# A sandwich block in FP32: second mix and divisions moved ahead of pair 8, two buffers for x2's parts, the residual x in its own buffer

**Profile.** How to read it: one execution, slowest core, us unless ns; L and a number is a source line. 1 busy time by engine, 2 the same in 40 slices (tenths; PEclk the granted TensorE clock), 3 DMA queues, 4 the chain that set the end, 5 groups by cost and what they waited for, 6 DMA issues and landing times.

```text
span 260.4 us, 6105 instructions
## 1 busy us (share of the span) xinstructions
PE 239.0 (92%) x2323; PEld 160.9 (62%) x2323; DVE 183.6 (71%) x482; ACT 131.8 (51%) x213; POOL 126.8 (49%) x141
## 2 busy tenths in 40 slices
PE   5999789978999999999988999999999979998990
PEld 2456558545676666566756675666675656877870
DVE  6278977789986738999976479999855753343316
ACT  2376537454773596249627774199244733233220
POOL 4341801104644784273357863623666438568552
PEclk9999999999999999999999999999999999999997
DMA  6951494115650604342567133433662016624101
GB/s 137 215 91 24 103 194 99 27 33 130 212 187 6 198 5 101 117 107 67 150 177 209 35 75 94 135 74 96 182 181 85 3 38 197 208 94 125 36 0 42
DMA packets 39023, 27.93 MB, mean 107 GB/s; under 512 B 17706, under 2 KB 30546, under 8 KB 38994
## 3 DMA queue, kind: packets, MB, share of 16 engines
q1 hardware_dynamic: 38418, 27.22, 39.5%
q0 software_dynamic: 144, 0.26, 0.6%
q10 hardware_dynamic: 432, 0.07, 0.2%
HBM read 22.72 MB, written 1.31 MB: 92 GB/s over the span
## 4 chain that ended last, share of the span: by engine, by line
PE 52%; SPq 15%; DVE 13%; ACT 5%; POOL 5%; issue 5%; DMA 3%; DVEq 0%; POOLq 0%; ACTq 0%
PE y_ps L1261 9%; SPq L338 8%; SPq L356 4%; PE y_ps L1055 3%; PE gate_ps L1215 3%; PE gate_ps L1216 3%; PE gate_ps L1217 3%; SPq L330 3%; PE score_ps L1055 3%; PE score_ps L1238 2%; DVE pair_sb L919 2%; PE y_ps L1238 2%; PE work_b L1170 2%; DMA route_wide<-route_dram 2%; PE work_a L1170 2%
## 5 line engine op out<-in xcount | busy, mean ns | idle before, releaser
L478 POOL TENSOR_TENSOR pair_sb<-pair_sb,route_wide 128x512 f32<-128x512 f32 x64 | 81.8, 1285 | 80.0 <-DMA route_wide<-route_dram 36.0
L676 ACT ACTIVATE pair_sb<-gate_ps 128x512 f32<-128x512 f32 x58 | 34.6, 596 | 62.3 <-PE gate_ps L1217 61.9
L1261 PE MATMUL y_ps<-pair_sb,down_t 128*128 128x512 f32 x96 | 50.7, 609 | 0.0
L1215 PE MATMUL gate_ps<-x_hi,gu_hi 128*128 128x512 f32 x58 | 37.7, 651 | 1.3 <-ACT pair_sb L676 0.9
L919 DVE TENSOR_TENSOR pair_sb<-pair_sb,up_even 128x512 f32<-128x512 f32 x32 | 21.9, 683 | 22.9 <-ACT pair_sb L676 13.0
L919 DVE TENSOR_TENSOR pair_sb<-pair_sb,up_odd 128x512 f32<-128x512 f32 x32 | 21.9, 684 | 22.1 <-ACT pair_sb L676 10.1
L1216 PE MATMUL gate_ps<-x_hi,gu_lo 128*128 128x512 f32 x58 | 22.9, 395 | 0.0
L1217 PE MATMUL gate_ps<-x_lo,gu_hi 128*128 128x512 f32 x58 | 22.9, 394 | 0.0
L846 DVE STREAM_TRANSPOSE probs_t<-probs 128x1024 f32<-128x1024 f32 x16 | 19.1, 1225 | 0.4 <-ACT probs L642 0.4
L1215 PEld LDWEIGHTS gate_ps<-x_hi,gu_hi 128*128 128x128 f32 x58 | 11.0, 190 | 12.3 <-issue 10.0
L835 DVE TENSOR_REDUCE row_max<-score_ps 128x8 f32<-128x512 f32 x28 | 17.9, 680 | 0.7 <-PE score_ps L1112 0.7
(11 more groups left out here) (239 smaller groups left out, 479.2 us busy)
## 6 DMA issues: line engine op xcount, KB each, us to landing
route_wide<-route_dram SPq DMA_DIRECT2D x128, 128.0 KB, 3.0
qk_parts<-qk_split SPq DMA_DIRECT2D x36, 68.0 KB, 2.1
heads_out<-in_L_attn_x SPq DMA_DIRECT2D x4, 256.0 KB, 3.3
pair_sb<-in_L_ffn_gate_up_proj SPq DMA_DIRECT2D x4, 256.0 KB, 5.4
route_wide<-in_L_ffn_gate_up_proj SPq DMA_DIRECT2D x4, 256.0 KB, 4.4
v_own<-v_rows SPq DMA_DIRECT2D x48, 18.0 KB, 1.9
x_sb<-in_L_attn_x SPq DMA_DIRECT2D x3, 256.0 KB, 3.7
out<-tail_sb SPq DMA_DIRECT2D x3, 256.0 KB, 2.4
```

The lines of the kernel that those rows point to most:

```text
L478: pool.tensor_tensor(hidden[:, p % HB, :], gated[:, n % GB, :], route_wide[:, n % RING, :], ALU.mult).then_inc(hidden_ready, 1)
L676: act.activation(silu_sb[:, p % 2, :], gate_bank(e, p), ACT.Silu).then_inc(silu_ready, 1)
L1215: pe.matmul(ps, w_hi, a_hi, start=start, stop=False)
L1261: pe.matmul(y_ps[:], down_t[:, p, :], hidden[:, p % HB, :], start=(p == 0), stop=(p == PAIRS - 1)).then_inc(down_done, 1)
```

**Timings so far.**

- time, median of 3 runs: 261.9 us (261.27 to 264.4)
- profiled execution: 262.18 us, span 260.4 us
- granted TensorE clock: 0.994
- PE busy: 239.0 us (92%)
- DVE busy: 183.6 us (71%)
- ACT busy: 131.8 us (51%)
- POOL busy: 126.8 us (49%)
- time of DMA packets of the largest queue: 39.5% of 16 engines' span

**Task.**

```python
x = x + layernorm(attention(layernorm(x)))     # 16 heads of 8, keys within +-16 of the query
x = x + layernorm(ffn(layernorm(x)))

def ffn(x):                                    # 40 experts, 32 with weights, 8 that return x itself
    scores = softmax(x @ classifier_weight.T)
    topk_idx = top_k(scores + bias, 6)
    w = scores[topk_idx] * 2.5                 # zero for the experts that are not taken
    out = x * w[:, 32:].sum(-1)
    for e in range(32):                        # every token goes through every expert
        gate, up = split(x @ Wgu[e].T)         # 64 wide each
        out += w[:, e] * ((silu(gate) * up) @ Wd[e].T)
    return out
```

**Modification.** In a step that has both a late sequence and a b, TensorE issues the second mix ahead of the gate products of pair 8 instead of behind its up products, and VectorE makes both divisions ahead of pair 8's product of gate and up. x2_hi and x2_lo get two buffers in turn, and their computation moves from slot -1 to slot -2, which on VectorE is from behind weigh_experts to ahead of it; ScalarE's write of x2_hi waits for the up products of the sequence before the last instead of the last. The x that is loaded again for the residual gets a buffer of its own instead of heads_out's, and its load is issued one slot earlier and waits for an earlier signal. The diff takes out no product: the seven unread ones on work_a in the third mixed step (`keep_clock(work_a[:], 7)`) stand in both kernels. Two of the moves do nothing in the first step, where there is no late sequence.

```diff
--- before.py
+++ after.py
@@ -155,10 +155,11 @@
         probs_t = sb("probs_t", [P, 2, HG, HALF * KW])
         denom_inv = sb("denom_inv", [P, 2, HT * HEADS])
         heads_out, heads_t = sb("heads_out", [P, TILES, P]), sb("heads_t", [P, S])
-        x_again = x_second = heads_out
+        x_second = heads_out
+        x_again = sb("x_again", [P, TILES, P])
         x2, x2_t = sb("x2", [P, TILES, P]), heads_t
         xn = x2
-        x2_hi, x2_lo = sb("x2_hi", [P, S], F32R), sb("x2_lo", [P, S], F32R)
+        x2_hi, x2_lo = sb("x2_hi", [P, 2, S], F32R), sb("x2_lo", [P, 2, S], F32R)
         r_max, r_sum, r_inv, zero_w = (sb(n, [P, TILES]) for n in ("r_max", "r_sum", "r_inv", "zero_w"))
         r_shift, r_exp, r_score, r_scaled, r_weight = (
             sb(n, [P, TILES, EXPERTS]) for n in ("r_shift", "r_exp", "r_score", "r_scaled", "r_weight"))
@@ -254,14 +255,14 @@
         TURNED_DVE = {(-8, 2): range(0, 4), (-5, 0): range(8, 12)}
 
 
-        SP_AT = dict(x_again=-7, parts=-3, values=(0, 1, 2, 3), values_second=(-6, -5, -4, -3), x=4, store=-6)
-        PE_AT = dict(values_second=(-6, 2), mix_second=(-8, 2), turn_heads=(-7, 2), project=(-6, 0), turn_xn=(-6, 2), queries_keys=(-5, 1),
+        SP_AT = dict(x_again=-8, parts=-3, values=(0, 1, 2, 3), values_second=(-6, -5, -4, -3), x=4, store=-6)
+        PE_AT = dict(values_second=(-6, 2), mix_second=(-8, 0), turn_heads=(-7, 2), project=(-6, 0), turn_xn=(-6, 2), queries_keys=(-5, 1),
                      turn_x2=(-3, 0), logits=(-3, 1), values=(-1, 0), turn_route=(-1, 2),
                      scores=((1, 1), (2, 2), (3, 2), (4, 2)), turn_y=(6, 0), mix_first=(7, 1))
         ACT_AT = dict(values_second=(-5, 0), take_heads=(-7, 1), first_norm=(-7, 2), take_xn=(-6, 2), queries=(-5, 2), second_norm=(-4, 0), keys=(-4, 1),
                       take_x2=(-3, 0), route_exp=(-2, 0), values=(-1, 0), take_route=(-1, 2), take_y=(4, 0),
                       exps=((3, 1), (4, 0), (6, 0), (6, 0)), tail_norm=(-8, 2))
-        DVE_AT = dict(divide=(-8, 2), first_statistics=(-8, 2), attention_statistics=(-6, 0), add_attention=(-5, 0),
+        DVE_AT = dict(divide=(-8, 0), first_statistics=(-8, 2), attention_statistics=(-6, 0), add_attention=(-5, 0),
                       route_shift=(-3, 1), route_scores=(-2, 0), find_top=(-2, 0),
                       weigh_experts=(-1, 0), queries_01=(-1, 1), queries_23=(0, 1),
                       shifts=((1, 1), (2, 2), (3, 2), (5, 0)), queries_01_second=(-5, 2), queries_23_second=(-1, 1), tail_statistics=(6, 2), tail_moments=(7, 2), last_statistics=(6, 0),
@@ -357,7 +358,7 @@
                                  rows[half, p:p + 1].partition_broadcast(INNER)).then_inc(route_in[n % RING], 16)
 
             def load_x_again(a):
-                sp.wait_ge(heads_turned, a + 1)
+                at_least(sp, x1_var_ready, a)
                 sp.dma_start(x_again[:],
                              x[bass.ds(a, 1)].rearrange("a (j p) h -> p (a j) h", p=P)).then_inc(x_again_in, 16)
 
@@ -661,8 +662,8 @@
 
             def high_x2(b):
                 act.wait_ge(x2_t_ready, b + 1)
-                at_least(act, up_done, b * PAIRS)
-                act.activation(x2_hi[:], x2_t[:], ACT.Copy).then_inc(x2_hi_ready, 1)
+                at_least(act, up_done, (b - 1) * PAIRS)
+                act.activation(x2_hi[:, b % 2], x2_t[:], ACT.Copy).then_inc(x2_hi_ready, 1)
 
             def take_route(b):
                 act.wait_ge(route_turned, b + 1)
@@ -724,7 +725,7 @@
                             e, p = pair_of(slot, late, early)
                             if e is not None:
                                 silu(e, p)
-                            if b is not None and slot == (-1 if late is not None else -3):
+                            if b is not None and slot == (-2 if late is not None else -3):
                                 high_x2(b)
                         if front is not None and at == ACT_AT["first_norm"]:
                             first_norm(a)
@@ -909,7 +910,7 @@
 
             def low_x2(s):
                 dve.wait_ge(x2_hi_ready, s + 1)
-                dve.tensor_tensor(x2_lo[:], x2_t[:], x2_hi[:].bitcast(F32), ALU.subtract).then_inc(x2_lo_ready, 1)
+                dve.tensor_tensor(x2_lo[:, s % 2], x2_t[:], x2_hi[:, s % 2].bitcast(F32), ALU.subtract).then_inc(x2_lo_ready, 1)
 
             def gate_up(e, p):
                 n = e * PAIRS + p
@@ -1226,10 +1227,10 @@
                         pe.wait_ge(shifted_ready, 2 * NSTAGE * (e + 2))
                 else:
                     at_least(pe, silu_ready, n - 1 if e < LAST and p in (6, 8) else n)
-                three_products(gate_bank(e, p), gu_hi[:, p, 0, :], gu_lo[:, p, 0, :], x2_hi[:], x2_lo[:],
+                three_products(gate_bank(e, p), gu_hi[:, p, 0, :], gu_lo[:, p, 0, :], x2_hi[:, e % 2], x2_lo[:, e % 2],
                                True, True).then_inc(gate_done, 1)
                 at_least(pe, gated_ready, n - 1)
-                three_products(up_ps[p % 2][:], gu_hi[:, p, 1, :], gu_lo[:, p, 1, :], x2_hi[:], x2_lo[:],
+                three_products(up_ps[p % 2][:], gu_hi[:, p, 1, :], gu_lo[:, p, 1, :], x2_hi[:, e % 2], x2_lo[:, e % 2],
                                True, True).then_inc(up_done, 1)
 
             def last_down(p, half):
@@ -1311,6 +1312,8 @@
                     for phase in range(3):
                         at = slot, phase
                         e, p = pair_of(slot, late, early)
+                        if late is not None and b is not None and at == PE_AT["mix_second"]:
+                            mix_values(b, 1)
                         if e is not None and phase == 1:
                             gate_and_up(e, p)
                         if late is None and b is not None and at == (0, 1):
@@ -1318,7 +1321,7 @@
                         if b is not None and at == ((0, 1) if late is None else PE_AT["turn_route"]):
                             turn_route(b, a)
                         if b is not None:
-                            if at == PE_AT["mix_second"]:
+                            if late is None and at == (-8, 0):
                                 mix_values(b, 1)
                             if at == PE_AT["turn_heads"]:
                                 turn_heads(b)
```

**After the run.** Change in run time: +1.4%.

| | before | changed |
|---|---|---|
| time, median | 261.92 us | 265.08 us |
| ratio, 95% interval | | 1.0135 (1.0104 to 1.0167) |
| profiled execution | 262.18 us, span 260.4 us | 267.77 us, span 266.0 us |
| granted TensorE clock in it | 0.994 | 0.979 |

The kernel became slower by 1.35%, which is 3.5 us (3.2 us between the medians); 262.6 us had been forecast, with a range up to 264.4. The profiled execution of the changed kernel is the longest of its 15 (267.77 us), so its rows show the effects at a larger size than the median has them.

A forecast was written before the change was run, and what follows sets the result against it. TensorE was taken to bound the kernel, with only its idle time changing. 261.9 - 0.75 + 1.8 = 262.95 us, put at 262.6 us because part of the r_weight delay may be absorbed; range 260.7 to 264.4 us.

The forecast's parts named there:

- The stops inside the second mix: TensorE stops with no releaser inside the second mix, 1.6 us over three times; might vanish or grow, counted as zero.
- TensorE bounds the kernel: Whole kernel: TensorE busy 92% of the span at clock 0.994; no products removed, so only its idle time can change.
- The earlier divisions: VectorE's divisions around the second mix: turning the heads did not wait for their results, so moving them releases nothing.
- x2_lo ahead of r_weight: VectorE's 0.68 us product for x2_lo now precedes r_weight, delaying it some 0.6 us, three times: +1.8 us.
- the two buffers: x2's two buffers let a sequence's first gate products start earlier: 0.25 us a step gained, 0.75 us in all.
- The residual's earlier load: The residual's x was in time before; loading it earlier only frees the DMA queue, on which TensorE doesn't wait.

**Why the prediction was wrong.**

The main cause of the loss is the second mix's new place on TensorE. The two mixes are 256 products of 36 columns with a weight load each; TensorE goes through 128 of them in 1.3 to 1.7 us and so through its instructions far faster than in the expert products. With pair 8's six long products behind both mixes instead of between them (in the second mixed step the starts of the two mixes lay 3.7 us apart before, 127.19 and 130.89 us, and 2.3 us after, 129.34 and 131.63 us), TensorE comes 1.4 us sooner to the end of the instructions that it has, and stands still until more are there. The stops grew by about that much, 4.8 us over three steps. With this part alone in the kernel before, the time rose by 1.01% (1.0062 to 1.0141) and the stops from 1.6 to 4.2 us; with only this part taken back, the loss fell from 1.35% to 0.63% and the stops to 2.1 us.

That the stop is a wait for instructions is shown by four facts. In the traces of all eight kernels measured, each of the three stops ends 1.3 to 1.6 us behind the end of a 16 KB packet of the instruction queue, always the 7th, 11th and 15th of its 18. It stands after the same number of TensorE's products, 978, 1,485 and 1,992, in the kernels before and after, although its place in the mix moved by six. With six unread products (1.3 us) ahead of each second mix it moved forward by 6, 12 and 18 products, and shortened by about what was added: stops 6.4 to 2.7 us, time 264.34 us and not 3.9 us more. And nothing that the mix reads or writes ended it.

The packets also show why the order matters. In the second mixed step the packet was through 3.7 us behind the start of the first mix before the change and 4.3 us behind it in the changed kernel. Over the three steps of all eight kernels it took 3.1 to 4.4 us with the old order and 2.8 to 4.3 us with the new one, so the order makes little difference to when it comes. TensorE had used up the instructions that it had 4.5 us behind the start of the first mix before the change, and 3.1 us behind it in the changed kernel. What asks for a packet, and when, isn't in the traces and stays open.

The stops cost twice, in idle time and in clock. In the profiled execution of the changed kernel TensorE was idle for 2.0 and 2.7 us, and shortly after each the granted clock was 0.50 to 0.55 (1.2 GHz for all or most of the time) in windows of 2.5 and 3 us. The Trainium skill, page "TensorE: Matmul & The Clock Gate", section "Part 1: The HAM clock gate (the "warmup" mystery)", gives these two levels, 1.2 GHz after idleness and 2.4 GHz when busy; the rows agree. In the kernel before no slice but the last was below 9 tenths. The same fall came at the end of a stop of 2.39 us in an execution of 265.6 us with the computation of x2's two parts put back behind r_weight; with the unread products, where no stop is longer than 0.93 us, there was none. An estimate of the clock's share: the span times what is missing of the granted clock is 3.0 us in the mean of the changed kernel's executions up to 267.21 us, and 1.5 us in that of 18 executions of the kernel before, so about 1.5 us of the 3.5. It isn't all: the changed kernel's five executions at a clock of 0.991 or more took 263.69 to 264.87 us. Nor does every longer stop show in the time: with the mix and the divisions moved alone, one execution with stops of 4.2 us and a clock of 0.997 took 261.5 us. How the loss divides between idle time and clock stays open to that extent.

Point by point:

- The stops inside the second mix "may vanish or grow; I count zero": this step failed. They grew from 1.6 to 6.4 us in the profiles, and the measured loss of 3.5 us is mostly theirs, with the fall of the clock behind them. The row, whose releaser is "issue", had a cause that the change acted on: how much time passes between 256 very short products. The clock, 0.994 before, wasn't in the sum either.
- TensorE bounds the kernel, and only its idle time can change: right for the work, its busy time is 239.0 and 238.0 us. The clock changed too, 0.994 against 0.979 in the profiled executions.
- The earlier divisions release nothing: wrong by a little. PE's waits on heads_t, the turned heads, went from 1.4 to 0.5 us, with the whole change and with the mix and the divisions moved alone. These 0.9 us are well below what the stops took.
- x2_lo ahead of r_weight costs 0.6 us three times, and the two buffers give 0.25 us three times: the direction was right and the size was not. The wait on r_weight rose by 1.0 us in all, not 1.8. The first gate products of a sequence start 0.46 us after the down product instead of 1.03 in the second mixed step, 0.57 us sooner and not 0.25 us, a term for which no row was given. With the computation of x2's two parts put back behind r_weight the wait fell by 0.9 us and the kernel was no faster (1.0175, 1.0148 to 1.0202, with everything else of the change in it).
- The residual's earlier load has no effect on TensorE: right for the total and wrong for the mechanism. Its wait for the turned heads had held back loads of route_wide. Without it they run during the mixes, and the stop in the first mixed step is 2.00 us instead of 1.18; in the kernel before, with this load alone moved, it was 1.18 us instead of 0.1. Putting the load back didn't lower the total (265.73 us, ratio 1.0135), and moving it alone in the kernel before didn't raise it measurably (1.0013, 0.998 to 1.0047).
- Open: what the 0.63% (0.31 to 0.94) consist of that remain with the mix put back. Candidates by the rows are the waits on r_weight (+1.0 us) and on heads_t (+1.9 us) and the stops (+0.5 us); none was shown alone to move the time.

**What to carry to other kernels.**

Many small matrix products in a row can use up instructions faster than they arrive, as the 256 products of the two mixes do here; long products between two such stretches aren't in the way, they are time in which the next instructions come. A stop that the profile puts down to "issue", in the middle of a run of equal instructions, should be checked for a fixed place in the stream: count the instructions up to it in two kernels, and look for a packet of the instruction queue shortly ahead of its end. If it is one, spread the small products, and expect that a long stop may have to be paid again in clock, as after those of 2.0 to 2.7 us here.

**What the runs showed of the hardware that was not expected.**

- A stop of TensorE in its instruction stream at the same count (978 products, then 507 and 507 more) in kernels with different orders of work, 0.1 to 2.7 us long. Each ends 1.3 to 1.6 us behind the end of a 16 KB packet of the instruction queue.
- Work put ahead of such a stop was free here: three times six products of 0.22 us, and the stops shrank by 3.7 us.
- In the first mixed step the stop is longer under DMA traffic: 1.18 us with a DMA share of 0.03 in the window from 76 to 78 us, and 2.00 us with one of 0.81. The packet of instructions was through 2.8 us after the start of the first mix in the one and 3.9 us in the other. In the later steps the load's place gave no such contrast.
